# The tail of a graph-network kernel: residual split into two f32r products, transposing mode, second batch norm on GpSimd

## The chip, the cores and the metric

One Trainium2 chip, one of its cores. The metric is the device time of one launch in microseconds (us), as the median of several runs; lower is better. The engines are PE (TensorE), ACT (ScalarE), DVE (VectorE), GpSimd (POOL in the profile) and SP, which here only issues transfers.

## The reference

An input x of 64 batches x 128 nodes x 128 channels goes through two residual blocks, each followed by a layer norm over the channels:

```python
x = _layernorm(x + _L0_gnn_ref(x, adj, ...), axis=-1)
x = _layernorm(x + _L1_gnn_ref(x, adj, ...), axis=-1)
```

The first block is two graph convolutions and four LSTMs over windows of 1 to 4 nodes. The second, which matters here, aggregates over a normalised adjacency, and then has

```python
h = jax.nn.relu(_batchnorm(x @ W1.T + b1, g1, be1))
out = h @ W2.T + b2
out = _batchnorm(out, g2, be2)
```

where `_batchnorm` takes mean and variance over all 64 x 128 rows, so no row of `out` is known before the last product. All is float32; `F32R` is a 32-bit type that PE multiplies in fewer passes than float32, with fewer bits, so a factor is kept as a rounded part (hi) and a rest (lo).

## The kernel before, in words

The kernel is written with an own instruction list for each engine, and semaphores between them; each engine runs its list in order. The 64 batches are handled in 16 groups of 4 (`G`, `GB`), a group being 512 columns (`NT`), and 4 groups (`Q`) make a round; there are 4 rounds (`ITERS`).

Stages, in order of time: the two graph convolutions and the one-node LSTM (to about 60 us), the LSTMs over windows (to 318 us), then the first layer norm with the aggregation and W1 (318 to 384 us, loop `norm_round` and `layer_norm`), the first batch norm's scalars, W2 (388 to 416 us), the second batch norm's scalars, and the tail.

*First layer norm.* In iteration `it`, PE transposes the residual and the hidden state into a bank (`to_nat`, L464), DVE takes statistics (L978), and `ln_scalars` (L942 to L960) makes a scale and a shift for 16 batches: nine DVE instructions on 128x16 numbers, most of which wait for the one before (`settle`), with a square root on ACT in the middle (`ln_root`, L663) and `newton` (L757 to L766) to refine it. DVE normalises the first group of a round (L992), ACT the other three (L672), into `x1s`. PE's `aggregate` (L478) follows, then ACT copies it (L653), W1 (`first_product`, L492), ACT's bias (L658) and DVE's statistics (L965). SP issues the staging of `res` and `hstage` for the next iterations (L277, L279) and saves `x1s` to `x1` (L284).

*W2.* ACT makes `hr` (L716), PE the products (L536), DVE adds a bias into `outT` (L1041), which has channels on the partitions, and takes statistics (L1044). `bn_scalars` (L1013) makes the scale and shift.

*Tail.* For each group: ACT applies the second batch norm in place (`bn2`, L725 to L728). PE has put `x1` into a bank by a product with the identity (`add_x1`, L542 to L546) and adds the transposed group by four products with the identity as moving operand (L559). DVE takes statistics of the sum (L1057), `ln_scalars` follows, with ACT's root of this round, and the groups are normalised into `x1`: in rounds 0 to 2 three by ACT (L742) and one by DVE (L1064), in round 3 two each. ACT waits for DVE's first normalising (`ln2_ready`). ACT's list, as written, sets the order: eight `bn2` ahead of the loop, the rest between the rounds:

```python
ln_root(r, ln2_var, ln2_sd, r % 2)
ahead = [(r + 2) * Q + q for q in range(Q if r + 2 < ITERS else 0)]
for g in ([(r + 2) * Q - 1] if 0 < r < ITERS - 1 else []) + ahead[:2]:
    bn2(g)
act.wait_ge(ln2_ready, r + 1)
```

SP sends each normalised group to memory (L303 to L307). GpSimd's whole list is the identity (L314, L316) and the split of the LSTM weights into hi and lo: seven pairs of a cast (L321) and a subtraction (L323), both of 128x512, between 12 and 27 us.

Of the kernel before, what the change touches and what calls it, by code (L numbers as in the profile page):

```python
# [25 lines left out]
P = 128  # L26
B = 64
# [49 lines left out]
def build(nc, xT_d, mats_d, lw_d, vecs_d, out_d):  # L77
    ctx = ExitStack()
    with ctx:
# [40 lines left out]
        h1 = at("h1", 32, [P, HC, G * NT])  # L120
        x1 = at("x1", 128, [P, B, P])
        res = at("res", 160, [P, Q, NT])
        x1s = at("x1s", 168, [P, Q, NT])
# [65 lines left out]
        w2_read, st2_done = Flag(sem("w2_read"), Q), sem("st2_done")  # L189
        bn2_done, sum_done = sem("bn2_done"), sem("sum_done")  # L190
        ln2_step, ln2_var, ln2_sd, ln2_ready = sem("ln2_step"), sem("ln2_var"), sem("ln2_sd"), sem("ln2_ready")
        out_act, out_dve, out_saved = sem("out_act"), sem("out_dve"), sem("out_saved")
# [10 lines left out]
        def batches(it, q):  # L203

            return bass.ds(it * (Q * GB) + q * GB, GB)

        def sum_bank(r, q):

            return bank[(4 if r % 2 == 0 else 0) + q]


        act_groups = lambda r: range(Q - 1 if r < ITERS - 1 else Q // 2)
        dve_groups = lambda r: range(act_groups(r).stop, Q)
# [41 lines left out]
        def _(sp):  # L255
# [47 lines left out]
            for r in range(ITERS):  # L303
                for q in (0, 3, 1, 2) if r < ITERS - 1 else (0, 2, 1, 3):
                    sp.wait_ge(*normalised(r, q))
                    own = slice((r * Q + q) * GB, (r * Q + q + 1) * GB)
                    sp.dma_start(out_d[:, own, :], x1[:, own, :]).then_inc(out_saved, 16)  # L307
# [3 lines left out]
        @block.gpsimd  # L311
        def _(pool):

            nc.gpsimd.memset(ident[:, :], 0.0).then_inc(ident_step, 1)  # L314
            pool.wait_ge(ident_step, 1)
            nc.gpsimd.affine_select(out=ident[:, :], in_=ident[:, :], compare_op=ALU.not_equal, fill=1.0,  # L316
                                    base=0, pattern=[[-1, P]], channel_multiplier=1).then_inc(ident_step, 1)

            pool.wait_ge(lw_in, 16)
            for k in range(7):  # L320
                nc.gpsimd.tensor_copy(lw_hi[:, k, :], lw_raw[:, k, :]).then_inc(lw_hi_ready, 1)  # L321
                pool.wait_ge(lw_hi_ready, k + 1)
                nc.gpsimd.tensor_tensor(lw_lo[:, k, :], lw_raw[:, k, :], lw_hi[:, k, :].bitcast(F32),  # L323
                                        ALU.subtract).then_inc(lw_ready, 1)


        @block.tensor
        def _(pe):
# [213 lines left out]
            def add_x1(r, q):  # L542
                g = r * Q + q
                nc.tensor.matmul(sum_bank(r, q)[:, :], ident[:, :],
                                 x1[:, g * GB:(g + 1) * GB, :].rearrange("p b d -> p (b d)"),
                                 start=True, stop=False)  # L546

            for q in range(Q):
                pe.wait_ge(x1_saved[q], 16 * ITERS)
            pe.wait_ge(w1_read.sem, w1_read.at(0, HC * G))  # L550
# [4 lines left out]
            for r in range(ITERS):  # L555
                for q in range(Q):
                    pe.wait_ge(bn2_done, r * Q + q + 1)
                    for k in range(GB):
                        last = nc.tensor.matmul(sum_bank(r, q)[:, k * P:(k + 1) * P],  # L559
                                                outT[:, (r * Q + q) * NT + k * P:(r * Q + q) * NT + (k + 1) * P],  # L560
                                                ident[:, :], start=False, stop=k == GB - 1)
                    last.then_inc(sum_done, 1)
                if r < ITERS - 1:
                    for q in range(0 if r else 1, Q):
                        if r:
                            pe.wait_ge(*normalised(r - 1, q))
                        add_x1(r + 1, q)
# [3 lines left out]
        def _(act):  # L571
# [153 lines left out]
            def bn2(g):  # L725
                own = outT[:, g * NT:(g + 1) * NT]
                nc.scalar.activation(own, own, ACT.Identity, bias=bnsm[:, 7, 2:3],
                                     scale=bnsm[:, 6, 2:3]).then_inc(bn2_done, 1)  # L728

            for g in range(2 * Q):  # L730
                bn2(g)
            for r in range(ITERS):
                ln_root(r, ln2_var, ln2_sd, r % 2)
                ahead = [(r + 2) * Q + q for q in range(Q if r + 2 < ITERS else 0)]

                for g in ([(r + 2) * Q - 1] if 0 < r < ITERS - 1 else []) + ahead[:2]:
                    bn2(g)
                act.wait_ge(ln2_ready, r + 1)
                for q in act_groups(r):
# [5 lines left out]
                    last.then_inc(out_act, 1)  # L745
                for g in ahead[2:3]:
                    bn2(g)


        @block.vector  # L750
        def _(dve):
# [187 lines left out]

            LN_STEPS = 4 + 4 + 1  # L940

# [109 lines left out]
            for r in range(ITERS):  # L1051
# [9 lines left out]
                for q in dve_groups(r):  # L1061
                    for k in range(GB):
# [3 lines left out]
                                               ALU.mult, ALU.add)  # L1066
                        if c == dve_groups(r).start * GB:
                            last.then_inc(ln2_ready, 1)
                        elif k == GB - 1:
                            last.then_inc(out_dve, 1)  # L1070
# [32 lines left out]
```

## Time and profile before

| what | us |
|---|---|
| median of three runs (456.28 to 456.79) | 456.36 |
| profiled execution | 456.66 |
| its span | 454.8 |
| PE busy | 435.7 |
| DVE busy | 328.0 |
| ACT busy | 302.6 |
| POOL busy | 14.0 |

The profile shows one execution. Times inside it count from the start of the span. A row such as `L742 ACT ...` names the line of the kernel, the engine, the operation, what it writes and reads, how many, and how long. PE's records of a float32 product come in pairs, one of a transpose alone. The mean granted clock of the core over the run was 0.995 of full speed.

### The profile page before, as it was taken

The page shows a single profiled execution, that of the slowest core. Times are in us where ns is not written, and L with a number is a line of the kernel's source. Part 1 is how long each engine was busy: PE and PEld are TensorE (multiplying, and loading weights), DVE is VectorE, ACT ScalarE, POOL GpSimd, SP SyncE. Part 2 cuts the span into 40 slices and gives each one's busy share as a digit, 9 for nine tenths or more (in the row PEclk, how much of TensorE's full clock was granted, in tenths as well). Part 3 has the DMA queues.
Part 4 walks back from the last instruction along what each step waited for, and adds up shares of the span by engine and source line. Part 5 has one row for each costly group of instructions (what it writes and reads, how often), then busy time and mean ns, then how long its engine had stood idle before and what let it go on. Part 6 is the DMA issues. An engine that isn't in the chain of part 4 may idle for free.

```text
span 454.8 us, 7063 instructions
## 1 busy us (share of the span) xinstructions
PE 435.7 (96%) x2298; PEld 352.8 (78%) x2298; DVE 328.0 (72%) x713; ACT 302.6 (67%) x530; POOL 14.0 (3%) x20
## 2 busy tenths in 40 slices
PE   8999999998999999999999999998989999999991
PEld 8998999987778789999998788877966756443761
DVE  5587777764777877777777756755666867687886
ACT  2556666683876686666666667656367896992995
POOL 0830000000000000000000000000000000000000
PEclk9999999999999999999999999999999999999997
DMA  8220200017000000000000000000674410000134
GB/s 312 95 93 2 92 0 0 0 48 323 1 0 0 0 0 2 0 2 0 0 0 0 1 0 2 0 0 2 232 265 180 155 71 23 0 1 1 50 136 185
DMA packets 11113, 25.89 MB, mean 57 GB/s; under 512 B 1361, under 2 KB 1361, under 8 KB 10833
## 3 DMA queue, kind: packets, MB, share of 16 engines
q1 hardware_dynamic: 10944, 25.32, 14.9%
q10 hardware_dynamic: 144, 0.26, 0.2%
q8 instruction: 13, 0.21, 0.2%
q14 instruction: 12, 0.09, 0.1%
HBM read 10.90 MB, written 4.19 MB: 33 GB/s over the span
## 4 chain that ended last, share of the span: by engine, by line
PE 73%; DVE 11%; ACT 11%; issue 3%; DMA 1%; DVEq 0%; ACTq 0%
PE bank L341 16%; PE bank L342 16%; PE bank L345 16%; PE bank L350 7%; PE bank L536 6%; PE bank L492 5%; PE bank L464 3%; PE bank L478 3%; ACT x L742 2%; DVE lnst L1057 1%; DVE hT L818 1%; DVE cell L810 1%; ACT gg L595 1%; DVE h_lo L826 1%; ACT gg L579 1%
## 5 line engine op out<-in xcount | busy, mean ns | idle before, releaser
L341 PE MATMUL bank<-h_hi,lw_lo 128*128 (+2 forms) x182 | 70.9, 390 | 2.3 <-ACT go L579 1.6
L342 PE MATMUL bank<-h_hi,lw_hi 128*128 (+2 forms) x182 | 70.3, 386 | 0.0
L345 PE MATMUL bank<-h_lo,lw_hi 128*128 (+2 forms) x182 | 69.9, 384 | 0.0
L639 ACT ACTIVATE gg<-cell 128x512 f32<-128x512 f32 (+1 forms) x50 | 30.7, 614 | 46.6 <-DVE cell L891 32.1
L579 ACT ACTIVATE gi<-bank,lbias 128x512 f32<-128x512 f32 (+1 forms) x66 | 44.0, 667 | 8.8 <-PE bank L345 8.5
L341 PE MATMUL bank<-hs_hi,lw_lo 128*128 128x512 f32 (+1 forms) x128 | 48.9, 382 | 0.0
L342 PE MATMUL bank<-hs_hi,lw_hi 128*128 128x512 f32 (+1 forms) x128 | 48.9, 382 | 0.0
L345 PE MATMUL bank<-hs_lo,lw_hi 128*128 128x512 f32 (+1 forms) x128 | 48.8, 382 | 0.0
L579 ACT ACTIVATE go<-bank,lbias 128x512 f32<-128x512 f32 (+1 forms) x66 | 44.5, 674 | 0.0
L579 ACT ACTIVATE gg<-bank,lbias 128x512 f32<-128x512 f32 (+1 forms) x66 | 44.3, 671 | 0.0
L341 PEld LDWEIGHTS bank<-h_hi,lw_lo 128*128 128x128 f32 x182 | 34.2, 188 | 10.7 <-ACT go L579 2.9
L345 PEld LDWEIGHTS bank<-h_lo,lw_hi 128*128 128x128 f32 x182 | 34.3, 188 | 6.4
L342 PEld LDWEIGHTS bank<-h_hi,lw_hi 128*128 128x128 f32 x182 | 34.2, 188 | 5.7
L579 ACT ACTIVATE gf<-bank,lbias 128x512 f32<-128x512 f32 (+1 forms) x32 | 21.2, 664 | 21.4 <-PE bank L345 21.4
L903 DVE TENSOR_TENSOR hbuf<-go,gg 128x512 f32<-128x512 f32 (+1 forms) x32 | 21.3, 665 | 15.5 <-ACT gg L639 15.5
L350 PE MATMUL bank<-mats,ynat 128*128 128x128 f32 x256 | 31.3, 276 | 0.1
L350 PEld LDWEIGHTS bank<-mats,ynat 128*128 128x128 f32 x256 | 30.4, 192 | 1.2 <-DVE ynat L804 0.5
L889 DVE TENSOR_TENSOR gi<-gi,gg 128x512 f32<-128x512 f32 (+1 forms) x32 | 21.3, 665 | 12.4 <-ACT gg L579 12.4
L492 PE MATMUL bank<-aggT,mats 128*128 128x512 f32 x64 | 29.1, 596 | 0.5 <-ACT aggT L653 0.5
L887 DVE TENSOR_TENSOR cell<-gf,cell 128x512 f32<-128x512 f32 (+1 forms) x32 | 21.3, 665 | 11.4 <-ACT gf L579 11.3
L536 PE MATMUL bank<-hr,mats 128*128 128x512 f32 x64 | 27.7, 594 | 1.0 <-ACT hr L716 1.0
L345 PEld LDWEIGHTS bank<-hs_lo,lw_hi 128*128 128x128 f32 x128 | 24.0, 188 | 4.3 <-DVE hs_lo L915 0.3
(113 smaller groups left out, 819.8 us busy)
## 6 DMA issues: line engine op xcount, KB each, us to landing
x_res<-xT_dram SPq DMA_DIRECT2D x1, 4096.0 KB, 12.3
x<-x1s SPq DMA_DIRECT2D x16, 256.0 KB, 2.3
out_dram<-x SPq DMA_DIRECT2D x16, 256.0 KB, 2.0
xt_in<-xT_dram SPq DMA_DIRECT2D x15, 256.0 KB, 3.2
res<-x_res SPq DMA_DIRECT2D x12, 256.0 KB, 2.4
hstage<-hT SPq DMA_DIRECT2D x12, 256.0 KB, 2.4
lw_raw<-lw_dram SPq DMA_DIRECT2D x1, 1792.0 KB, 8.8
mats<-mats_dram SPq DMA_DIRECT2D x1, 384.0 KB, 5.4
```

The source lines that it names most:

```text
L341: nc.tensor.matmul(out, lw_lo[:, wk, cols], hi, start=start, stop=False)
L342: nc.tensor.matmul(out, lw_hi[:, wk, cols], hi, start=False, stop=False)
L345: return nc.tensor.matmul(out, lw_hi[:, wk, cols], lo, start=False, stop=stop)
L350: last = nc.tensor.matmul(bank[q][:, k * P:(k + 1) * P], data[:, q, k * P:(k + 1) * P], moving, start=True, stop=True)
L464: last = nc.tensor.matmul(bank[q][:, cols], data, ident[:, :], start=part == 0, stop=part == 1, is_transpose=True)
L492: nc.tensor.matmul(bank[(4 if q in (0, 3) else 6) + h][:, :], w1T[:, h, :], aggT[:, q, :], start=True, stop=True).then_inc(w1_done, 1)
L536: last = nc.tensor.matmul(bank[q][:, :], w2T[:, h, :], hr[:, q, h, :], start=h == 0, stop=h == HC - 1)
L579: nc.scalar.activation(out, src, ACT.Tanh if g == TANH_G else ACT.Sigmoid, bias=lbias[:, p - 1, g:g + 1]).then_inc(done.sem, 1)
L639: nc.scalar.activation(gg[:, s, 0:n], cell[:, s, 0:n], ACT.Tanh).then_inc(w.tanh_ready, 1)
L887: V.tensor_tensor(c, f, c, ALU.mult).then_inc(w.term, 1)
L889: V.tensor_tensor(i, i, g, ALU.mult).then_inc(w.term, 1)
L903: V.tensor_tensor(h_places(p, it, j, s)[0], tb(go[:, s, :], p), tb(gg[:, s, :], p), ALU.mult).then_inc(w.h_full, 1)
```

## The change

- GpSimd splits `x1` into `x1_hi` (in the place of the dead `x_res`) and `x1_lo` (in place of `x1`), group by group, once the staging is done and the group is saved; it also makes an f32r identity. Sixteen pairs of a cast and a subtraction.
- `add_x1` becomes two f32r products, and PE waits for the whole split ahead of the first.
- The products that transpose `outT` run in transposing mode.
- Of the second batch norm's 16 groups ACT makes the first three, GpSimd the other 13.
- ACT normalises all four groups of rounds 0 to 2 (round 3 stays at two and two), and waits for the last of DVE's small steps instead of DVE's first normalising. SP sends the groups in order.

```diff
--- before.py
+++ after.py
@@ -119,6 +119,9 @@
         x_res = at("x_res", 96, [P, B, T])
         h1 = at("h1", 32, [P, HC, G * NT])
         x1 = at("x1", 128, [P, B, P])
+        x1_hi = at("x1_hi", 96, [P, B, P], F32R)
+        x1_lo = at("x1_lo", 128, [P, B, P], F32R)
+        ident_r = at("ident_r", 196, [P, P], F32R)
         res = at("res", 160, [P, Q, NT])
         x1s = at("x1s", 168, [P, Q, NT])
         aggT = at("aggT", 176, [P, Q, NT])
@@ -187,8 +190,9 @@
         bn_step, bn_var, bn_sd, bn_ready = sem("bn_step"), sem("bn_var"), sem("bn_sd"), sem("bn_ready")
         hr_ready, w2_done = sem("hr_ready"), Flag(sem("w2_done"), Q)
         w2_read, st2_done = Flag(sem("w2_read"), Q), sem("st2_done")
-        bn2_done, sum_done = sem("bn2_done"), sem("sum_done")
-        ln2_step, ln2_var, ln2_sd, ln2_ready = sem("ln2_step"), sem("ln2_var"), sem("ln2_sd"), sem("ln2_ready")
+        x1_hi_ready, x1_lo_ready = sem("x1_hi_ready"), sem("x1_lo_ready")
+        bn2_act, bn2_pool, sum_done = sem("bn2_act"), sem("bn2_pool"), sem("sum_done")
+        ln2_step, ln2_var, ln2_sd = sem("ln2_step"), sem("ln2_var"), sem("ln2_sd")
         out_act, out_dve, out_saved = sem("out_act"), sem("out_dve"), sem("out_saved")
 
         ihw = lambda p: p - 1
@@ -204,12 +208,17 @@
 
             return bass.ds(it * (Q * GB) + q * GB, GB)
 
+        LN_STEPS = 4 + 4 + 1
+        LN_COUNTED = Q * GB + LN_STEPS
+
         def sum_bank(r, q):
 
             return bank[(4 if r % 2 == 0 else 0) + q]
 
 
-        act_groups = lambda r: range(Q - 1 if r < ITERS - 1 else Q // 2)
+        act_groups = lambda r: range(Q if r < ITERS - 1 else Q // 2)
+        BN2_ACT = Q - 1
+        bn2_ready = lambda g: (bn2_act, g + 1) if g < BN2_ACT else (bn2_pool, g + 1 - BN2_ACT)
         dve_groups = lambda r: range(act_groups(r).stop, Q)
 
         def normalised(r, q):
@@ -301,7 +310,7 @@
 
 
             for r in range(ITERS):
-                for q in (0, 3, 1, 2) if r < ITERS - 1 else (0, 2, 1, 3):
+                for q in range(Q) if r < ITERS - 1 else (0, 2, 1, 3):
                     sp.wait_ge(*normalised(r, q))
                     own = slice((r * Q + q) * GB, (r * Q + q + 1) * GB)
                     sp.dma_start(out_d[:, own, :], x1[:, own, :]).then_inc(out_saved, 16)
@@ -322,6 +331,24 @@
                 pool.wait_ge(lw_hi_ready, k + 1)
                 nc.gpsimd.tensor_tensor(lw_lo[:, k, :], lw_raw[:, k, :], lw_hi[:, k, :].bitcast(F32),
                                         ALU.subtract).then_inc(lw_ready, 1)
+            pool.wait_ge(res_t_done, Q)
+            nc.gpsimd.tensor_copy(ident_r[:, :], ident[:, :]).then_inc(ident_step, 1)
+            for q in range(Q):
+                pool.wait_ge(res_in[q], 32 * (ITERS - 1))
+            for g in range(G):
+                own = x1[:, g * GB:(g + 1) * GB, :].rearrange("p b d -> p (b d)")
+                hi, lo = (x[:, g * GB:(g + 1) * GB, :].rearrange("p b d -> p (b d)") for x in (x1_hi, x1_lo))
+                pool.wait_ge(x1_saved[g % Q], 16 * (g // Q + 1))
+                nc.gpsimd.tensor_copy(hi, own).then_inc(x1_hi_ready, 1)
+                pool.wait_ge(x1_hi_ready, g + 1)
+                nc.gpsimd.tensor_tensor(lo, own, hi.bitcast(F32), ALU.subtract
+                                        ).then_inc(x1_lo_ready, 1)
+
+            pool.wait_ge(bn_ready, 2)
+            for g in range(BN2_ACT, G):
+                own = outT[:, g * NT:(g + 1) * NT]
+                nc.gpsimd.tensor_scalar(own, own, bnsm[:, 6, 2:3], bnsm[:, 7, 2:3], ALU.mult, ALU.add
+                                        ).then_inc(bn2_pool, 1)
 
 
         @block.tensor
@@ -541,12 +568,13 @@
 
             def add_x1(r, q):
                 g = r * Q + q
-                nc.tensor.matmul(sum_bank(r, q)[:, :], ident[:, :],
-                                 x1[:, g * GB:(g + 1) * GB, :].rearrange("p b d -> p (b d)"),
-                                 start=True, stop=False)
-
-            for q in range(Q):
-                pe.wait_ge(x1_saved[q], 16 * ITERS)
+                for k, part in enumerate((x1_hi, x1_lo)):
+                    nc.tensor.matmul(sum_bank(r, q)[:, :], ident_r[:, :],
+                                     part[:, g * GB:(g + 1) * GB, :].rearrange("p b d -> p (b d)"),
+                                     start=k == 0, stop=False)
+
+            pe.wait_ge(ident_step, 3)
+            pe.wait_ge(x1_lo_ready, G)
             pe.wait_ge(w1_read.sem, w1_read.at(0, HC * G))
             for q in range(Q):
                 add_x1(0, q)
@@ -554,11 +582,11 @@
             add_x1(1, 0)
             for r in range(ITERS):
                 for q in range(Q):
-                    pe.wait_ge(bn2_done, r * Q + q + 1)
+                    pe.wait_ge(*bn2_ready(r * Q + q))
                     for k in range(GB):
                         last = nc.tensor.matmul(sum_bank(r, q)[:, k * P:(k + 1) * P],
                                                 outT[:, (r * Q + q) * NT + k * P:(r * Q + q) * NT + (k + 1) * P],
-                                                ident[:, :], start=False, stop=k == GB - 1)
+                                                ident[:, :], start=False, stop=k == GB - 1, is_transpose=True)
                     last.then_inc(sum_done, 1)
                 if r < ITERS - 1:
                     for q in range(0 if r else 1, Q):
@@ -725,17 +753,13 @@
             def bn2(g):
                 own = outT[:, g * NT:(g + 1) * NT]
                 nc.scalar.activation(own, own, ACT.Identity, bias=bnsm[:, 7, 2:3],
-                                     scale=bnsm[:, 6, 2:3]).then_inc(bn2_done, 1)
-
-            for g in range(2 * Q):
+                                     scale=bnsm[:, 6, 2:3]).then_inc(bn2_act, 1)
+
+            for g in range(BN2_ACT):
                 bn2(g)
             for r in range(ITERS):
                 ln_root(r, ln2_var, ln2_sd, r % 2)
-                ahead = [(r + 2) * Q + q for q in range(Q if r + 2 < ITERS else 0)]
-
-                for g in ([(r + 2) * Q - 1] if 0 < r < ITERS - 1 else []) + ahead[:2]:
-                    bn2(g)
-                act.wait_ge(ln2_ready, r + 1)
+                act.wait_ge(ln2_step, (r + 1) * LN_COUNTED)
                 for q in act_groups(r):
                     for k in range(GB):
                         c = q * GB + k
@@ -743,8 +767,6 @@
                             x1[:, r * Q * GB + c, :], sum_bank(r, q)[:, k * P:(k + 1) * P], ACT.Identity,
                             bias=lnsm[:, r % 2, 7, c:c + 1], scale=lnsm[:, r % 2, 4, c:c + 1])
                     last.then_inc(out_act, 1)
-                for g in ahead[2:3]:
-                    bn2(g)
 
 
         @block.vector
@@ -937,7 +959,6 @@
                     assert left is None
             step_parts(*window_steps([(4, PAIRS[4] - 1, 3, 1)]))
 
-            LN_STEPS = 4 + 4 + 1
 
             def ln_scalars(st, var_sem, sd_sem, count, half=0):
 
@@ -1064,9 +1085,7 @@
                         last = V.tensor_scalar(x1[:, r * Q * GB + c, :], sum_bank(r, q)[:, k * P:(k + 1) * P],
                                                lnsm[:, half, 4, c:c + 1], lnsm[:, half, 7, c:c + 1],
                                                ALU.mult, ALU.add)
-                        if c == dve_groups(r).start * GB:
-                            last.then_inc(ln2_ready, 1)
-                        elif k == GB - 1:
+                        if k == GB - 1:
                             last.then_inc(out_dve, 1)
```

## Rows read from the trace of the kernel before

**Rows 1.** The page: busy time by engine, and a costly group of instructions.

```profile
PE 435.7 (96%) x2298; PEld 352.8 (78%) x2298; DVE 328.0 (72%) x713; ACT 302.6 (67%) x530; POOL 14.0 (3%) x20
...
L342 PE MATMUL bank<-hs_hi,lw_hi 128*128 128x512 f32 (+1 forms) x128 | 48.9, 382 | 0.0
```

**Rows 2.** The chain that ended last, in order of time: start, length, what.

```profile
420.84 1.17 PE bank L559 x8
...
425.64 0.19 DVE lnsm L947
...
427.76 0.42 DVE x L1064
...
428.20 4.30 ACT x L742 x12
```

**Rows 3.** The timeline of the tail: start, length, engine, line, operation, idle before.

```profile
441.47 3.73 PE L559 MATMUL bank<-ident,outT 128*128 128x128 f32 x32
...
446.98 0.22 ACT L663 ACTIVATE lnsm<-lnsm 128x16 f32<-128x16 f32 x1 [0.66 <-DVE lnsm L953]
...
448.14 0.17 DVE L958 SCALAR_TENSOR_TENSOR lnsm<-lnsm 128x16 f32<-128x16 f32 x1
...
448.79 2.90 ACT L742 ACTIVATE x<-bank,lnsm 128x128 f32<-128x128 f32 x8 [1.60 <-DVE x L1064]
```

**Rows 4.** The timeline of PE's first transposes, 318 to 322 us: first and last of 32.

```profile
318.27 0.30 PE L464 MATMUL bank<-ident,x_res 128*128 128x128 f32 x1 [0.42 <-DVE hT L903]
...
321.82 0.28 PE L464 MATMUL bank<-ident,hT 128*128 128x128 f32 x1
```

**Rows 5.** Stretches: length, busy PE, PEld, DVE, ACT, POOL, granted clock, DMA share, GB/s.

```profile
316.00:320.00 4.00, 3.58 (x32) 3.41 (x31) 1.95 (x5) 1.92 (x2) 0.00 (x0) 1.00 0.14 52
320.00:326.00 6.00, 6.00 (x56) 6.00 (x55) 5.49 (x27) 0.60 (x3) 0.00 (x0) 1.00 0.85 315
...
449.00:452.00 3.00, 0.00 (x0) 0.00 (x0) 1.99 (x7) 2.70 (x8) 0.00 (x0) 0.64 0.28 104
```

**Rows 6.** The timeline of GpSimd while it splits the LSTM weights.

```profile
12.46 0.61 POOL L321 CAST lw_hi<-lw_raw 128x512 fp32r<-128x512 f32 x1 [10.98 <-DMA lw_raw<-lw_dram]
13.16 1.27 POOL L323 TENSOR_TENSOR lw_lo<-lw_raw,lw_hi 128x512 fp32r<-128x512 f32 x1
14.37 0.61 POOL L321 CAST lw_hi<-lw_raw 128x512 fp32r<-128x512 f32 x1
...
23.93 1.08 POOL L321 CAST lw_hi<-lw_raw 128x512 fp32r<-128x512 f32 x1
```

**Rows 7.** The timeline of DVE in the same stretch.

```profile
13.37 1.09 DVE L798 TENSOR_TENSOR lbias<-vecs 128x16 f32<-128x16 f32 x1
14.38 2.10 DVE L804 TENSOR_TENSOR ynat<-bank,mats 128x512 f32<-128x512 f32 x3
...
23.35 1.20 DVE L810 TENSOR_TENSOR cell<-gi,gg 128x512 f32<-128x512 f32 x1 [2.67 <-ACT go L579]
...
28.01 0.69 DVE L810 TENSOR_TENSOR cell<-gi,gg 128x512 f32<-128x512 f32 x1
```

**Rows 8.** Lines of SP's transfers: issue times, ns, first and last start; time to landing.

```profile
L279 SPq DMA_DIRECT2D hstage<-hT x12: 501/514/610, 318.8 to 352.3; - x12
...
DMA to landing us min/median/max: 2.4/2.4/3.5
...
L284 SPq DMA_DIRECT2D x<-x1s x16: 486/492/569, 326.6 to 374.4; - x16
```

**Rows 9.** The timeline of the layer norm of iteration 3 and PE behind it.

```profile
363.28 0.18 DVE L947 TENSOR_TENSOR lnsm<-lnst 128x16 f32<-128x16 f32 x1
...
363.94 3.60 PE L492 MATMUL bank<-aggT,mats 128*128 128x512 f32 x8
...
365.79 0.17 DVE L958 SCALAR_TENSOR_TENSOR lnsm<-lnsm 128x16 f32<-128x16 f32 x1
...
367.60 2.05 PE L478 MATMUL bank<-ahatT,x1s 128*128 128x128 f32 x16
...
375.48 7.22 PE L492 MATMUL bank<-aggT,mats 128*128 128x512 f32 x16
```

## The prediction, made before the changed kernel was seen

> **What bounds the kernel now.** I read the page first, then the chain in order of time, then the timeline of the tail, and last the places where GpSimd has worked so far. Read the page [rows 1] for who has time: PE is busy for 96% of the span and GpSimd for 3%, so the change gives work to an idle engine. But an average doesn't say what the tail waits for.
>
> The chain in order of time does [rows 2]. Behind ACT's first affine activation come PE's first group (420.84, 1.17 us) and 16 statistics on DVE up to 425.64; from 428.20 on it is ACT's groups of 12 normalising activations, with affine ones between. PE doesn't stand in it again. ACT begins to normalise round 0 at 428.20 and round 3 at 448.79 [rows 2, 3], so a round takes 6.9 us. So the tail is a loop of ACT: 12 x 0.358 us (4.30 / 12), the affine activations of later groups, and a root with DVE's small steps behind it. Only before the last round does ACT wait for DVE, whose steps end at 448.31 [rows 3].
>
> **The change, part by part.** The profiled execution took 456.66 us with a span of 454.8; the median of the three runs shown is 0.3 below it. I sum against 456.66 and take 0.3 off.
>
> *x1's two products.* The like products of f32r with 512 columns are busy 0.38 us in the mean [rows 1], so two take at most 0.8 us a group. The old add is hidden: it fills PE between sums, behind ACT's normalising, and so is the new one. Gain: none. PE's new wait stands behind W2's last product and ahead of the first sum at 420.84; it costs nothing if GpSimd has split x1 by then (below).
>
> *Transposing mode.* 32 transposes started between 318.27 and 321.82, 0.1145 us apart, and one lasts 0.28 [rows 4]. Four take 3 x 0.1145 + 0.28 = 0.62 us in place of 1.17, so DVE's statistics of round 0 start at 421.46 instead of 422.01: 0.55 gained, once. Later sums are hidden. The granted clock stood at 1.00 while PE ran those transposes [rows 5]. The Trainium skill (TensorE: Matmul & The Clock Gate, Part 4) says that transposes don't count as activity for the full clock; by that the first four would take some 0.3 us more here, and what follows is hidden. The rows decide: I add nothing.
>
> *The affine step and ACT.* ACT makes groups 0 to 2 as now, then has only normalising: 16 x 0.358 = 5.73 us a round instead of 4.30 and the affine activations. But its next root now stands behind them, and after the root it idles while DVE makes the small steps, since nothing is left to fill the gap. Root to last step took 446.98 to 448.31, 1.34 us [rows 3]. A round is 5.73 + 1.34 + 0.03 = 7.1 us, as much as now. Without any disturbance: small steps of round 0 from 425.08 (425.64 - 0.55) and 2.1 us long (425.64 to DVE's first normalising, 427.76 [rows 2]), ACT from 427.2 (it no longer waits for DVE's first normalising), round 3 at 427.2 + 3 x 7.1 = 448.5, the last 8 activations 2.90 us, end 451.4 against 451.69 now [rows 3]. So even undisturbed the change is worth 0.3 us. DVE loses four normalising operations a round; that is hidden, for statistics (3.3 us) and steps fit into ACT's 5.73. Output transfers wait for the same last groups; SP's new order delays none of them.
>
> *GpSimd's affine groups* have no row. Bounds: the cast of 128x512 with one input, 0.61 us, and the two-input subtraction, 1.27 us [rows 6]. I take 0.61, as it has one tensor input like the cast. Groups 3 to 15 then run from 420.0 to 427.9, always ahead of PE. The Trainium skill (GPSIMD Engine Reference, 4.1) calls one-input work roughly line rate; with its 1.2 GHz that would be an estimated 0.43 us, and the sum below would be about 2 us lower. The row for the cast speaks against it.
>
> *Two engines at one port.* This is what I expect to decide. While GpSimd worked, DVE operations with both inputs in SBUF stood still [rows 6, 7]. The sum of two 128x16 biases took 1.09 us: it began at 13.37 and ended at 14.46, with the subtraction that GpSimd ran from 13.16 to 14.43. An operation of that shape takes 0.17 or 0.18 in the layer norm [rows 9]. The cell product took 1.20, against 0.69 undisturbed. The reverse holds too: a cast on GpSimd took 1.08 instead of 0.61 while that cell product ran. DVE operations with one input in PSUM were untouched (three in 2.10 us) [rows 7]. So whoever comes second waits for a whole instruction. The Trainium skill (SBUF — State Buffer, Who interferes with whom) states the same as an exclusive lock; these rows agree.
>
> A layer norm's small steps are nine such operations of 128x16, most waiting for the one before. GpSimd's next instruction is ready whenever one lets go, so each step should wait for one GpSimd instruction. Two places:
>
> (a) Split against the layer norm of iteration 3. GpSimd may start when the last staging transfer has landed: 352.3 + 2.4 = 354.7 [rows 8]. A cast with its subtraction takes 1.91 us (12.46 to 14.37) [rows 6]; 16 groups 30.6, so to about 387 with DVE's turns. Its own inputs come in time: x1's last transfer is issued at 374.4 [rows 8]. The steps of iteration 3 run at 363.28 to 365.96, in the middle of it, and PE's next products start at 367.60, with 0.06 of PE idle before [rows 9]: no slack. Mean wait (0.61 + 1.21) / 2 = 0.91, with the step itself 1.09. If operations that follow without a wait go together there are 7 waits, else 9. By 7: variance at 366.3 (the first waits 0.5, two more 1.09 each, all with their own time), root and reciprocal to 366.85, four more steps to 371.2: +5.2 us. By 9: 373.3, +7.3. I take the middle, +6.2. ACT and PE are in order behind it, so all of it reaches the end. In GpSimd's queue nothing but the affine groups stands behind the split's waits. The first batch norm's steps, behind the last products (375.48 + 7.22 [rows 9]), then come after the split's end and pay nothing.
>
> PE idles those 6.2 us. At the end of this kernel the mean clock was 0.64 in 449 to 452 [rows 5], PE's last products having started at 441.47 and taken 3.73 [rows 3]. So the clock may be down when PE resumes. Nothing shows how fast it returns; bounds 0 and +9.3 (the next products and the last of that phase, 2.05 + 7.22 us [rows 9], at half the clock). The stall outlasts that idle stretch at the end only a little, so I take +1.0, near the lower bound.
>
> (b) Affine groups against the steps of round 0. At 425.08 GpSimd has 4.7 of 13 instructions left. Each step waits 0.61 and takes 0.18 until they run out: last step at 429.5 to 429.95, say 429.7, instead of 427.2. Round 3 starts at 451.0, end 453.9: +2.2 against now. Rounds 1 to 3 find GpSimd idle.
>
> *The split ahead of the sums:* done at 387, needed before 420.84: nothing. The identity's copy on GpSimd at about 322 [rows 4] may cost one wait of 0.3 at most.
>
> Sum: 456.66 + 6.2 + 1.0 + 2.2 = 466.1 profiled, **465.8** as median. With the bounds of (a) 5.2 to 7.3, the clock 0 to 4, (b) 1.5 to 3: 463 to 470.7.
>
> **Rivals.**
> *Not slower: the chain of steps keeps the port, or one-input instructions don't take it.* Then (a) costs the first wait of 0.5 at most, (b) nothing, and the undisturbed 0.3 is gained: 456.9 at most, 456.4 without the wait, median 456.1 to 456.6. For it: only one of the blocked operations was as small as these steps, and none was a chain of steps. Against: the cast that waited. It decides if a step waits under 0.1 us on average. Chance 0.18.
> *GpSimd gets in only at every other step*: (a) +3, (b) +1.2, no clock loss: 460.6. Chance 0.14.
> *The affine instruction costs 1.27 like the two-input one.* Then at 425.08 nine are left and the steps of round 0 end at 434.2 to 436.9, 8.3 late: (b) +8.0, median 471.6. PE still gets its groups in time (13 x 1.27 = 16.5, to 436.5). Chance 0.11.
>
> **How the numbers follow.** Forecast 0.57. Two tenths of a per cent, 0.9 us, is about what a measurement of this kernel can tell from no change. The first rival lies within 0.3 of now: 0.13 same, 0.05 faster. The others are slower: 0.82. The range 457.5 to 472.5 holds the forecast's own 463 to 470.7, the second rival and the middle of the third, and leaves out the first.
>
> **What would show it.** Right: GpSimd busy from about 355 to 387 in pairs; the steps of iteration 3 at some 0.7 to 1.2 us each; PE idle for 5 us or more before the aggregate of iteration 3; the same, shorter, in round 0 of the tail, and rounds 7.1 us apart on ACT. Wrong: steps still 0.21 apart under a busy GpSimd; rounds clearly under 7 us; or GpSimd's affine instruction far from 0.61.

## The result and the profile after

The changed kernel takes 461.99 us (461.44 to 462.34, four runs) against 456.32 before in the same series. The ratio is 1.0122 (95% interval 1.0105 to 1.014): slower by 5.7 us. The forecast's direction held and the time lies inside its range, but 3.8 us below the forecast.

First the page of the changed kernel: busy time by engine, and GpSimd's busy tenths in 40 slices of 11.5 us.

```profile
PE 429.5 (93%) x2234; PEld 350.6 (76%) x2234; DVE 328.3 (71%) x701; ACT 298.2 (65%) x529; POOL 53.6 (12%) x66
...
POOL 0830000000000000000000000000001994002600
```

Against [rows 1], GpSimd has 40 us of work more, PE and ACT have 6 and 4 us less, and the kernel is slower. The slices show where to look: one block of GpSimd in the first layer norm, one in the tail.

**The first block.** DVE's small steps of the layer norm of iteration 3, changed kernel (start, length, engine, line, operation):

```profile
363.43 0.19 DVE L968 TENSOR_TENSOR lnsm<-lnst 128x16 f32<-128x16 f32 x1
363.53 0.18 DVE L969 SCALAR_TENSOR_TENSOR lnsm<-lnst 128x16 f32<-128x16 f32 x1
363.75 1.14 DVE L971 SCALAR_TENSOR_TENSOR lnsm<-lnsm 128x16 f32<-128x16 f32 x1
364.92 0.52 DVE L974 SCALAR_TENSOR_TENSOR lnsm<-lnsm 128x16 f32<-128x16 f32 x1
365.36 0.17 DVE L976 TENSOR_TENSOR lnsm<-lnst 128x16 f32<-128x16 f32 x1
365.72 0.25 DVE L781 RECIPROCAL lnsm<-lnsm 128x16 f32<-128x16 f32 x1 [0.19 <-ACT lnsm L691]
366.01 0.78 DVE L783 SCALAR_TENSOR_TENSOR lnsm<-lnsm 128x16 f32<-128x16 f32 x1
366.83 0.52 DVE L785 TENSOR_TENSOR lnsm<-lnsm 128x16 f32<-128x16 f32 x1
367.38 0.17 DVE L787 SCALAR_TENSOR_TENSOR lnsm<-lnsm 128x16 f32<-128x16 f32 x1
367.59 1.12 DVE L979 SCALAR_TENSOR_TENSOR lnsm<-lnsm 128x16 f32<-128x16 f32 x1
```

And GpSimd in the same moments:

```profile
362.90 0.61 POOL L342 CAST x_hi<-x 128x512 fp32r<-128x512 f32 x1
363.59 1.27 POOL L344 TENSOR_TENSOR x_lo<-x,x_hi 128x512 fp32r<-128x512 f32 x1
364.80 0.61 POOL L342 CAST x_hi<-x 128x512 fp32r<-128x512 f32 x1
365.49 1.27 POOL L344 TENSOR_TENSOR x_lo<-x,x_hi 128x512 fp32r<-128x512 f32 x1
366.71 0.61 POOL L342 CAST x_hi<-x 128x512 fp32r<-128x512 f32 x1
367.40 1.29 POOL L344 TENSOR_TENSOR x_lo<-x,x_hi 128x512 fp32r<-128x512 f32 x1
```

Read them side by side. The step at 363.75 ends at 364.89, the subtraction at 364.86; the next step ends at 365.44, the cast at 365.41. Each step that waits ends 0.03 us after the GpSimd instruction it waited for, so its own 0.17 lies inside the wait. Five of nine wait: 0.97, 0.35, 0.61, 0.35 and 0.95 us above 0.17, in all 3.2, or 0.65 each. The other four run in the pause that GpSimd makes behind each cast, waiting for its own result (365.41 to 365.49). The steps take 5.28 us, against 2.68 [rows 9]; of the 3.2 us, 0.6 had been a wait for ACT's root before, as the same place in the kernel before shows (0.80 of idle, 0.19 above):

```profile
364.87 0.25 DVE L759 RECIPROCAL lnsm<-lnsm 128x16 f32<-128x16 f32 x1 [0.80 <-ACT lnsm L663]
```

GpSimd isn't slowed by these small steps: its pairs start 1.91 us apart as in [rows 6].

PE behind it, and the stretches (length, busy PE, PEld, DVE, ACT, POOL, granted clock, DMA share, GB/s) of the changed kernel:

```profile
370.35 3.46 PE L505 MATMUL bank<-ahatT,x1s 128*128 128x128 f32 x16 [2.67 <-DVE x1s L1013]
...
379.10 7.22 PE L519 MATMUL bank<-aggT,mats 128*128 128x512 f32 x16
```

```profile
366.00:369.00 3.00, 1.69 (x4) 0.38 (x2) 2.67 (x5) 0.93 (x2) 2.92 (x4) 1.00 0.00 0
369.00:372.00 3.00, 1.65 (x9) 1.65 (x10) 3.00 (x7) 2.46 (x6) 2.84 (x4) 0.79 0.19 68
372.00:375.00 3.00, 3.00 (x12) 2.32 (x12) 1.87 (x4) 2.68 (x8) 2.88 (x4) 0.64 0.30 112
375.00:378.00 3.00, 3.00 (x13) 1.63 (x12) 1.39 (x2) 2.83 (x7) 2.88 (x3) 1.00 0.25 93
```

PE idles 2.67 us, then runs for a part of the time at the lower of its two clock levels, 1.2 GHz (means of 0.79 and 0.64): the same 16 records take 3.46 us instead of 2.05 [rows 9]. The last products of the phase start 3.62 us later than before (379.10 against 375.48): 0.15 was there ahead of the steps, 2.60 is the wait, 0.87 the clock.

**The tail.** GpSimd's affine groups, then DVE's waiting steps of round 0, then ACT's rounds, changed kernel:

```profile
423.66 9.89 POOL L350 TENSOR_SCALAR outT<-outT,bnsm 128x512 f32<-128x512 f32 x13 [37.82 <-DVE bnsm L1048]
```

```profile
429.13 0.65 DVE L971 SCALAR_TENSOR_TENSOR lnsm<-lnsm 128x16 f32<-128x16 f32 x1
429.81 0.72 DVE L974 SCALAR_TENSOR_TENSOR lnsm<-lnsm 128x16 f32<-128x16 f32 x1
...
431.34 0.72 DVE L785 TENSOR_TENSOR lnsm<-lnsm 128x16 f32<-128x16 f32 x1
432.10 0.72 DVE L787 SCALAR_TENSOR_TENSOR lnsm<-lnsm 128x16 f32<-128x16 f32 x1
432.85 0.72 DVE L979 SCALAR_TENSOR_TENSOR lnsm<-lnsm 128x16 f32<-128x16 f32 x1
```

```profile
433.60 5.70 ACT L766 ACTIVATE x<-bank,lnsm 128x128 f32<-128x128 f32 x16 [2.82 <-DVE lnsm L979]
...
440.56 5.70 ACT L766 ACTIVATE x<-bank,lnsm 128x128 f32<-128x128 f32 x16 [1.15 <-DVE lnsm L979]
...
447.52 5.70 ACT L766 ACTIVATE x<-bank,lnsm 128x128 f32<-128x128 f32 x16 [1.16 <-DVE lnsm L979]
...
454.48 2.90 ACT L766 ACTIVATE x<-bank,lnsm 128x128 f32<-128x128 f32 x8 [1.16 <-DVE lnsm L979]
```

One affine group costs 0.76 us (9.89 / 13). Here there is no pause to slip into: steps that follow one another run 0.75 us apart, one for each affine group. Again five of nine wait, and the steps take 4.8 us instead of 2.1. Rounds are 6.96 us apart, and behind each root ACT idles 1.16 us. Round 3 starts 5.69 us later than in [rows 3]: 3.6 from the first block, 1.8 at round 0, 0.3 from the rounds.

### The profile page after: what moved, and what is told of

The parts are those of the page before. It is cut to its first block, busy times and chain, and to the rows that moved or that the text cites. A ratio compares the mean times of both kernels' runs of the same rounds, so it can differ in the third digit from the quotient of the medians.

```text
span 460.5 us, 6972 instructions
## 1 busy us (share of the span) xinstructions
PE 429.5 (93%) x2234; PEld 350.6 (76%) x2234; DVE 328.3 (71%) x701; ACT 298.2 (65%) x529; POOL 53.6 (12%) x66
## 4 chain that ended last, share of the span: by engine, by line
PE 72%; DVE 12%; ACT 11%; issue 3%; DMA 1%; DVEq 0%; ACTq 0%
PE bank L368 16%; PE bank L369 16%; PE bank L372 16%; PE bank L377 7%; PE bank L563 6%; PE bank L519 5%; ACT x L766 4%; PE bank L505 3%; PE bank L491 3%; DVE hT L840 1%; DVE cell L832 1%; ACT gg L623 1%; ACT go L607 1%; DVE h_lo L848 1%; PE bank L362 1%
```

## The experiments

The theory: two waits at the port that GpSimd and DVE share cost 3.6 us (with the clock behind the first) and some 2.7. The main rival: the loss is PE's and ACT's, by the new products, the clock and the longer rounds. Medians of the kernel before were 456.68, 456.28, 456.52 and 456.35 in the four series.

**1. The split paused.**

```diff
             for g in range(G):
...
+                if g == 4:
+                    pool.wait_ge(bn_ready, 1)
                 pool.wait_ge(x1_saved[g % Q], 16 * (g // Q + 1))
```

> The changed kernel with one wait more: GpSimd splits four groups (355 to 363 us), then pauses until the first batch norm's scalars are made and splits the other twelve beside W2, where DVE has no operation with two inputs in SBUF. Port theory: the steps of the layer norm of iteration 3 take 2.7 us again in place of 5.3, PE's clock stays up behind them, and the median falls by 3.6 us, from 462.0 to 458.4. Rival (the loss comes from the new products, the transposing mode and ACT's longer rounds in the tail): the median stays within 0.5 us of 462.0.

Measured: 458.78. DVE's timeline, first and last of the steps:

```profile
363.53 0.19 DVE L970 TENSOR_TENSOR lnsm<-lnst 128x16 f32<-128x16 f32 x1
...
366.04 0.18 DVE L981 SCALAR_TENSOR_TENSOR lnsm<-lnsm 128x16 f32<-128x16 f32 x1
```

The steps took 2.7 us (363.53 to 366.22), the clock stayed at 1.00 from 363 to 375. Moving GpSimd's work and nothing else gave 3.2 us back.

**2. The affine groups paused.**

```diff
             for g in range(BN2_ACT, G):
+                if g == BN2_ACT + 6:
+                    pool.wait_ge(ln2_step, LN_COUNTED)
```

> The changed kernel with another wait: GpSimd makes its first six affine groups, then pauses until DVE has finished the small steps of round 0, and makes the other seven behind them. Port theory: these steps take 2.1 us in place of 4.8, ACT starts to normalise 2.7 us earlier, the rounds stay 6.96 us apart, median 459.3. Rival (the tail's loss is ACT's 16 normalising activations a round, or PE's clock): median within 0.5 us of 462.0.

Measured: 459.23, 2.8 us less. First and last step of round 0:

```profile
428.49 0.19 DVE L970 TENSOR_TENSOR lnsm<-lnst 128x16 f32<-128x16 f32 x1
...
430.39 0.17 DVE L981 SCALAR_TENSOR_TENSOR lnsm<-lnsm 128x16 f32<-128x16 f32 x1
```

They took 2.1 us (428.49 to 430.56), the rounds stayed 6.95 us apart.

**3. Both.**

> Both waits. Port theory: 462.0 less 3.6 and less 2.7, so 455.7, that is 0.6 us under the kernel before (the prediction's undisturbed sum said 0.3 under). Rival (port accounts for part only): anything from 457 to 462.

Measured: 455.79, ratio 0.9987 (0.9977 to 0.9997). The two costs add, and with both gone the rest of the change is worth a little: 0.9 us between the medians of this series, 0.6 by the ratio.

**4. The split alone, in the kernel before.**

```diff
+            for g in range(G):
...
+                nc.gpsimd.tensor_copy(hi, own).then_inc(x1_hi_ready, 1)
+                pool.wait_ge(x1_hi_ready, g + 1)
+                nc.gpsimd.tensor_tensor(hi, own, hi.bitcast(F32), ALU.subtract).then_inc(x1_lo_ready, 1)
```

> The kernel before, and GpSimd's split of x1 alone beside it: the casts and subtractions run at the same times and into the same place, but nothing uses them (the rest is written over the rounded part), the sums are made as before. Port theory: the steps of iteration 3 lengthen by 2.6 us and PE's clock falls behind them, median 456.3 + 3.6 = 459.9. Rival (the split is free, the loss is in the tail): 456.3.

Measured: 460.09, ratio 1.0081 (1.006 to 1.0101). Its steps (timeline of DVE) show the same pattern as the changed kernel's, to 0.01 us:

```profile
363.44 1.13 DVE L963 SCALAR_TENSOR_TENSOR lnsm<-lnsm 128x16 f32<-128x16 f32 x1
364.60 0.52 DVE L966 SCALAR_TENSOR_TENSOR lnsm<-lnsm 128x16 f32<-128x16 f32 x1
...
367.27 1.12 DVE L971 SCALAR_TENSOR_TENSOR lnsm<-lnsm 128x16 f32<-128x16 f32 x1
```

So work whose result nobody uses, on an engine that was idle, costs 3.4 us. (PE also waits for the end of this split ahead of its sums, which begin some 30 us later.) The rival is out for this half.

**5. Fills in place of the split.** The edit is shown against run 4:

```diff
-                nc.gpsimd.tensor_copy(hi, own).then_inc(x1_hi_ready, 1)
...
+                nc.gpsimd.memset(own, 0.0).then_inc(x1_hi_ready, 1)
```

> The kernel before, and 48 fills of 128x2048 with zeros on GpSimd in place of the split, from the same moment (about 355 us), so GpSimd is at least as busy through the steps of iteration 3 but reads no tensor. Theory A (it is GpSimd's reading that stops DVE's second input): the steps take 2.7 us as in the kernel before, median 456.5. Theory B (any work of GpSimd on SBUF stops them): each waiting step waits for a fill, steps longer than 5 us, median over 459.

Measured: 457.35 (457.09 to 459.30 in eight runs), neither number. GpSimd's fills on the page (they ran from 354.75 to 444.08), then the timeline of DVE: the first and the last step of iteration 3, two operations of the first batch norm, and the first of these two in the second batch norm.

```profile
L332 POOL MEMSET x_hi<- 128x2048 f32 x48 | 86.6, 1805 | 331.4 <-DMA hstage<-hT 328.7
```

```profile
363.05 0.19 DVE L956 TENSOR_TENSOR lnsm<-lnst 128x16 f32<-128x16 f32 x1
...
365.56 0.17 DVE L967 SCALAR_TENSOR_TENSOR lnsm<-lnsm 128x16 f32<-128x16 f32 x1
...
385.03 1.34 DVE L1028 TENSOR_SCALAR bnsm<-mv 128x2 f32<-128x2 f32 x1
385.11 1.27 DVE L1029 TENSOR_SCALAR bnsm<-mv 128x2 f32<-128x2 f32 x1
...
420.96 0.15 DVE L1028 TENSOR_SCALAR bnsm<-mv 128x1 f32<-128x1 f32 x1
```

Through the steps GpSimd ran fills of 1.8 us almost without a gap, and all steps took what they take alone (363.05 to 365.73): a busy GpSimd isn't enough, as theory A has it. That it is the reading of the casts and subtractions which stops the steps fits this run; no run separates it from their other differences to a fill. The 1.1 us come from elsewhere: two tiny operations with one input, SBUF to SBUF, took 1.3 us where they take 0.17 in the changed kernel (at 388.88). The two-input steps right behind them were free. The Trainium skill (SBUF — State Buffer, Who interferes with whom) names this operation as one that can take both ports, and says that against GpSimd's writes alone a two-input operation doesn't wait; these rows agree, on one occurrence. Not every such operation waits: on 128x1, in the second batch norm, it took 0.15 us with the fills still running. The profiled run is one of two that took 459.3 us. Behind the wait PE idled 2.18 us ahead of W2, its clock was 0.79 and 0.78 from 388 to 396, and W2's products took 29.43 us instead of 27.73. The other six runs took 457.1 to 457.5 and have no trace.

**6. PE kept warm through the stall.**

```diff
+                if isinstance(it, int) and it == ITERS - 1 and q == 0:
+                    keep_warm(bank[4], 10)
                 pe.wait_ge(x1_act if q else x1_dve, it * (Q - 1) + q if q else it + 1)
```

> The changed kernel, and ten products of zeros on PE (two records each) ahead of the aggregate of iteration 3, to fill the stall. Theory (the stall costs 2.6 us by waiting and 0.9 by the clock): the steps take 5.3 us as in the changed kernel, the granted clock stays at 1.00 in 369 to 375, the aggregate's 16 records take 2.05 us in place of 3.46, median 462.0 - 0.9 = 461.1. Rival (the longer aggregate is not the clock): 462.0.

Measured: 461.34. The steps still took 5.5 us (362.78 to 368.30), the clock stayed at 1.00, and the aggregate is back (timeline of PE):

```profile
366.87 2.39 PE L362 MATMUL bank<-zeros 128*128 128x128 f32 x20
369.95 2.05 PE L507 MATMUL bank<-ahatT,x1s 128*128 128x128 f32 x16 [0.68 <-DVE x1s L1015]
```

(The wait for the bank's readers moves ahead of the filling products, since they write into it.) Waiting and clock are two costs. From the start of the aggregate to that of the last products it is 7.87 us here (369.95 to 377.82) and 7.88 in the kernel before, against 8.75 in the changed kernel: the 0.87 is back. The median gained 0.65; the steps took 0.24 more in this profile, as they met GpSimd's pairs at another moment.

**7. The split without its pause.** The cast of the next group stands ahead of this group's subtraction:

```diff
+            for g in range(G + 1):
+                if g < G:
...
+                    nc.gpsimd.tensor_copy(group(x1_hi, g), group(x1, g)).then_inc(x1_hi_ready, 1)
+                if g:
+                    pool.wait_ge(x1_hi_ready, g)
+                    nc.gpsimd.tensor_tensor(group(x1_lo, g - 1), group(x1, g - 1), group(x1_hi, g - 1).bitcast(F32),
+                                            ALU.subtract).then_inc(x1_lo_ready, 1)
```

> The changed kernel, with the split's instructions in another order: the next group's cast stands ahead of this group's subtraction, so that GpSimd never waits for its own cast and the 0.08 us of gap behind each cast is gone. Theory (a second step slips through that gap, which is why five steps waited where the prediction had seven to nine): without the gap each step that depends on the one before waits for one instruction, the steps of iteration 3 take 7 to 10 us in place of 5.3, median 464 to 467. Rival (the port comes free for a step whether GpSimd waits or not): steps of about 5.3 us, median within 0.5 us of 462.0.

Measured: 465.54, ratio 1.02 (1.0184 to 1.0216). DVE's timeline, four of the steps:

```profile
363.84 1.30 DVE L970 SCALAR_TENSOR_TENSOR lnsm<-lnst 128x16 f32<-128x16 f32 x1
365.18 0.51 DVE L972 SCALAR_TENSOR_TENSOR lnsm<-lnsm 128x16 f32<-128x16 f32 x1
365.73 1.19 DVE L975 SCALAR_TENSOR_TENSOR lnsm<-lnsm 128x16 f32<-128x16 f32 x1
366.84 0.64 DVE L977 TENSOR_TENSOR lnsm<-lnst 128x16 f32<-128x16 f32 x1
```

Now eight of nine steps wait, they take 7.3 us (363.74 to 371.03), and PE's idle time of 4.67 us costs more clock behind it: a mean of 0.50 from 372 to 378, and the way from the aggregate to the last products is 1.8 us longer than in the kernel before, in place of 0.87. A pair on GpSimd takes 1.78 us instead of 1.91, so a split that is 7% faster makes the kernel 3.6 us slower. Nearly every step waits, as the prediction had assumed for the changed kernel. But a wait is 0.69 us in the mean, and the steps lose 4.6 us against 2.68, less than the 5.2 to 7.3 of the forecast.

**8. No split, the old add.** Without the split's loop, and `add_x1` as before:

> The changed kernel without the split: x1 is added by the one float32 product as before, all the rest of the change stays. Theory (the two f32r products gain nothing, since the adds are hidden behind ACT; the split costs 3.6): as with the split paused, 458.4 to 458.8. Rival (the shorter products carry a part of the tail): above 459.5.

Measured: 458.56, against 458.78 with the split paused: the f32r products show no gain. One thing differs: the granted clock was 1.00 in 424 to 430, where the changed kernel has 0.72. The old adds keep PE busy almost up to the first sum; the new ones end at 421.84 and leave it idle to 424.45.

**9. The ordinary mode instead of transposing.**

```diff
-                                                ident[:, :], start=False, stop=k == GB - 1, is_transpose=True)
+                                                ident[:, :], start=False, stop=k == GB - 1)
```

> The changed kernel with the products that turn the groups made in the ordinary mode as before. Theory: two records each again, the first group 0.5 us later, the rest hidden: median 462.5. The skill's rule (TensorE: Matmul & The Clock Gate, Part 4: transposes don't count as activity): the granted clock in 424 to 430 rises from 0.72 towards 1.00, which may give some of the 0.5 back. Rival (the transposing mode itself holds up the tail): under 461.5.

Measured: 464.28, so the transposing mode is worth 2.3 us in the changed kernel, not 0.5. The clock in 424 to 430 was 0.72 again, so here it isn't the transposes that let it down. ACT's root of round 2 shows where most went:

```profile
448.50 0.22 ACT L691 ACTIVATE lnsm<-lnsm 128x16 f32<-128x16 f32 x1 [1.43 <-DVE lnsm L974]
```

It waits 1.43 us for DVE, whose statistics waited for sums that PE made at a lower clock (a mean of 0.58 in 437 to 444): two records for a turn put PE back on the path, one doesn't (0.61 was the clock there in the changed kernel). Round 2 loses 1.5 us. Round 0 loses another 1.2: its statistics end 2.1 us later behind the sums, and the steps win 0.8 of it back, since GpSimd has fewer groups left beside them.

**10. The same with both pauses.**

> Both pauses, and the products that turn the groups in the ordinary mode. The transposing mode was worth 2.3 us beside the undisturbed GpSimd (464.3 against 462.0) where 0.5 was foreseen. Theory (the rest is PE's lower clock, in the first sums and again in round 2): here the clock was 1.00 in 420 to 424, so the first sums lose 0.5 us only, and round 2, whose sums fall into a stretch at 0.53, loses about 1.5 as there: median 455.8 + 2.0 = 457.8, with the loss split so in the profile. Rival (the ordinary mode costs the same everywhere): the first sums lose over 1 us again.

Measured: 457.2 (455.95 to 458.48 in ten runs, a wide spread). The premise failed: in the profiled run the clock was not 1.00 in 420 to 424,

```profile
420.00:424.00 4.00, 3.78 (x19) 3.79 (x20) 1.22 (x6) 1.58 (x3) 3.93 (x6) 0.58 0.00 0
```

and the first group alone lost 1.1 us (as in run 9), all four 2.4, as the rival has it; round 2 lost 0.8. So the clock in that stretch isn't the same in every run (1.00 in the profile of run 3), and how much of the mode's worth is the clock's stays open. In the median the mode is worth 1.4 us here, 1.7 if each run is set against the kernel before of its own series.

**11. The root ahead of the last group.** On both pauses, ACT takes the next root before the fourth group, and PE adds each group of x1 just ahead of its turn:

```diff
-                ln_root(r, ln2_var, ln2_sd, r % 2)
+                if r == 0:
+                    ln_root(0, ln2_var, ln2_sd, 0)
                 act.wait_ge(ln2_step, (r + 1) * LN_COUNTED)
                 for q in act_groups(r):
+                    if q == Q - 1:
+                        ln_root(r + 1, ln2_var, ln2_sd, (r + 1) % 2)
```

> Both pauses, and in the tail ACT takes the next round's root ahead of its last group, so that DVE's steps run beside that group; PE adds each group of x1 just ahead of its transposes, so that statistics can start group by group. Theory (a round is 5.70 us of activations and 1.26 of idle behind the root): rounds 6.0 us apart in place of 6.96, median 455.8 - 2.9 = 452.9. Rival (PE at its lower clock or DVE becomes the bound): rounds of 6.5 us or more, median 454.5 or more.

Measured: 453.10, ratio 0.9928 (0.9914 to 0.9941): faster than both kernels. ACT has hardly a gap left from round 1 on:

```profile
432.47 5.67 ACT L772 ACTIVATE x<-bank,lnsm 128x128 f32<-128x128 f32 x16
437.95 0.30 ACT L694 ACTIVATE lnsm<-lnsm 128x16 f32<-128x16 f32 x1
438.05 5.78 ACT L772 ACTIVATE x<-bank,lnsm 128x128 f32<-128x128 f32 x16
```

Each of these runs of 16 spans the last group of one round and three of the next, 5.6 us in place of 6.96.

**12. Three bursts.** One pause more, ahead of group `BN2_ACT + 10`, for round 1's steps:

> The version with both pauses and the early root, and one pause more: GpSimd's affine groups in three bursts of 6, 4 and 3, the last behind the steps of round 1, which the second burst of seven still stretched (from 430.24 to 433.69 with four waits). Port theory: round 1's steps end about 1.1 us earlier, median 453.1 - 1.1 = 452.0. Rival (ACT would have been busy until then anyway): 453.1.

Measured: 453.05, no difference to 453.10. The profile does show the gain in its place: ACT's normalising takes from 427.38 to 447.37 here and from 426.94 to 448.12 in the run above, 1.2 us less. But this profiled run came to that point 0.4 us later, and the five runs spread over 1.6 us (451.84 to 453.41). For the median it is inconclusive.

## Why the prediction was right, and where its size was off

- *Two engines at one port*: right, and shown. Pausing GpSimd takes the loss away (1 to 3), its split alone brings it (4), and fills, which read nothing, leave the steps alone (5).
- *(a), the split against the layer norm*: the mis-sized term. Forecast +6.2 with bounds 5.2 and 7.3; measured +2.6. Two things in it were off. The first is "GpSimd's next instruction is ready whenever one lets go, so each step should wait for one GpSimd instruction". Behind each cast GpSimd waits for its own semaphore, and one more step slips in, so five waits stand where seven to nine were counted. That gap of about 0.08 us could be read in [rows 6] (13.07 to 13.16). The second is the size, "Mean wait (0.61 + 1.21) / 2 = 0.91, with the step itself 1.09". The step's own time lies inside the wait, and the five waits are 0.65 us in the mean. Run 7 closes the gap and so shows the second error alone: eight waits of 0.69 in the mean, and +4.6. That ACT had been 0.6 us late for the root doesn't explain the difference: the sum put root and reciprocal right behind the variance, and so had counted it.
- *The clock behind the stall*: forecast +1.0, measured 0.87 in the trace, and run 6 gives it back. That the size fits is luck: it was meant for a stall of 6.2 us, and the stall was 2.67; behind the 4.67 of run 7 it is 1.8. The reason given was off too: the stall was to outlast the idle stretch at the end, but the clock fell here behind only 2.67 us of it.
- *(b), affine groups against round 0*: forecast +2.2, measured +2.1 on the tail. An affine group costs 0.76 us, not 0.61, nearer to the cast than to the subtraction. Two errors even out, by luck: a step with its wait takes one affine group, 0.75 us, where the sum had a wait of 0.61 and the step's 0.18 behind it. So the steps lost 2.7 us where the sum had 2.5.
- *The split's end and the first batch norm*: forecast about 387, and nothing to pay; the last subtraction ends at 385.84, since GpSimd isn't slowed, and the batch norm's steps from 388.88 on take 0.16 or 0.17 us each.
- *The undisturbed sum of -0.3*: run 3 gives -0.9 between medians (-0.1 to -1.1 by the interval of the ratio), of the right sign and small, as argued: rounds on ACT are about as long as before (6.95 us in run 3, 6.86 before).
- *x1's products, no gain*: right (run 8). That the shorter adds leave PE idle ahead of the first sum, and its clock low, was missed; DVE's statistics of round 0 take 3.62 us behind these sums, and 3.26 in run 8.
- *Transposing mode, 0.55 once, and the rule on the clock set aside*: the first group gained 0.5 as worked out, but later sums are hidden only in this mode: without it the kernel loses 2.3 us (run 9), in rounds 2 and 0. That part of the step, "later sums are hidden", holds only while PE needs one record for a turn. Setting the rule aside was right as far as runs show it: the clock in 424 to 430 was 0.72 with the mode and without it (run 9), and 1.00 with the mode behind the old adds (run 8).
- *Of the rivals*, the steps that keep the port fell with runs 1 to 4, and the affine group at 1.27 us with its row. The second, a wait at every other step, comes nearest in (a), where +3 was its price, but not in (b), where it had +1.2. With 460.6 it lies 1.4 us from the measured time, nearer than the forecast, though it left out the clock, and run 7 shows that what lets steps through is GpSimd's pause.

## What to carry to other kernels

Before giving work to an idle GpSimd, look for chains of tiny DVE operations with two inputs in SBUF in the same stretch, and count up to one GpSimd instruction for each; if the work can be put beside DVE operations that read PSUM or one tensor (here the W2 stage), the same work is free (run 1). Where an engine bounds a loop, look at what it waits for at the loop's turn: moving work away from ACT shortened nothing, since the root and the steps behind it set the round, and taking the root one group earlier, with the sums made group by group, gave 2.7 us (run 11 against run 3; 2.3 with each set against the kernel before of its own series).

## What was unexpected about the hardware

- A step that waits ends 0.03 us after the GpSimd instruction does, and GpSimd's pairs keep their 1.91 us: beside operations as small as these DVE pays for the meeting and GpSimd doesn't. Beside a 128x512 product of DVE it does pay: its cast took 1.08 us instead of 0.61 [rows 6, 7].
- GpSimd's fills of 128x2048 (1.8 us each) left two-input steps alone and held up two 128x2 operations with one input for 1.2 us, but not the same operation on 128x1 (0.15 us).
- Idle stretches of PE of 2.6 to 2.7 us were followed by the lower clock in several of these runs, and in the same place not in others (1.00 in 420 to 424 of run 3, 0.58 in run 10). In run 5 it was low behind 2.18 us (0.79 and 0.78 in 388 to 396).
